# The low-order subtractions of expert weights: from GpSimd and VectorE to VectorE alone

**Profile.** How to read it: one execution, slowest core, us unless ns; L and a number is a source line. 1 busy time by engine, 2 the same in 40 slices (tenths; PEclk the granted TensorE clock), 3 DMA queues, 4 the chain that set the end, 5 groups by cost and what they waited for, 6 DMA issues and landing times.

```text
span 766.8 us, 12034 instructions
## 1 busy us (share of the span) xinstructions
PE 719.1 (94%) x3154; PEld 583.3 (76%) x3154; DVE 600.0 (78%) x1055; ACT 214.9 (28%) x304; POOL 129.4 (17%) x59
## 2 busy tenths in 40 slices
PE   8999999999988999799998899998987979999897
PEld 7788888888866887688886688886765757788675
DVE  6866554777698879887769887678999989777894
ACT  4232222112233124311223312132352433113320
POOL 0000000000044003410004400004515245000450
PEclk9999999999998999899999899999898999999899
DMA  7386522490035404450004540004664656100000
GB/s 247 111 343 245 193 109 68 149 359 29 28 137 185 158 27 137 152 190 27 27 27 137 187 155 27 27 27 141 214 233 137 207 183 195 72 27 27 28 15 27
DMA packets 33089, 96.14 MB, mean 125 GB/s; under 512 B 3377, under 2 KB 6450, under 8 KB 31154
## 3 DMA queue, kind: packets, MB, share of 16 engines
q1 hardware_dynamic: 18816, 70.79, 26.4%
q10 hardware_dynamic: 14258, 25.19, 9.7%
HBM read 79.19 MB, written 16.78 MB: 125 GB/s over the span
## 4 chain that ended last, share of the span: by engine, by line
PE 66%; DVE 20%; issue 10%; DVEq 3%; DMA 1%; SPq 0%; ACT 0%
PE bank L748 21%; PE bank L750 21%; PE bank L749 21%; DVE w_lo L550 4%; DVE row L661 3%; PE bank L821 3%; DVE late L661 3%; DVE row L667 3%; DVE hid_split L550 2%; DVE early L634 1%; DVE row L634 1%; DVEq L188 1%; DMA l_raw<-l_w 1%; DVE late L667 0%; DVEq L634 0%
## 5 line engine op out<-in xcount | busy, mean ns | idle before, releaser
L748 PE MATMUL bank<-w_hi,x_split 128*128 128x512 f32 x512 | 211.8, 414 | 18.9 <-DVE w_lo L550 18.9
L750 PE MATMUL bank<-w_hi,x_split 128*128 128x512 f32 x512 | 205.2, 401 | 0.0
L749 PE MATMUL bank<-w_lo,x_split 128*128 128x512 f32 x512 | 205.1, 401 | 0.0
L386 ACT ACTIVATE early<-early 128x512 f32<-128x512 f32 x64 | 40.4, 632 | 397.4 <-DVE early L634 397.4
L748 PEld LDWEIGHTS bank<-w_hi,x_split 128*128 128x128 f32 x512 | 99.5, 194 | 40.7 <-DVE w_lo L550 18.6
L277 POOL TENSOR_TENSOR w_lo<-raw_late,w_hi 128x1024 fp32r<-128x1024 f32 x42 | 111.9, 2686 | 75.2 <-ACT w_hi L405 75.2
L748 PE MATMUL bank<-w_hi,hid_split 128*128 128x512 f32 x256 | 104.6, 409 | 18.0 <-DVE hid_split L550 18.0
L750 PEld LDWEIGHTS bank<-w_hi,x_split 128*128 128x128 f32 x512 | 99.3, 194 | 22.4
L749 PEld LDWEIGHTS bank<-w_lo,x_split 128*128 128x128 f32 x512 | 99.5, 194 | 19.1
L277 POOL TENSOR_TENSOR w_lo<-raw,w_hi 128x1024 fp32r<-128x1024 f32 x7 | 16.9, 2410 | 537.1 <-ACT w_hi L405 537.1
L750 PE MATMUL bank<-w_hi,hid_split 128*128 128x512 f32 x256 | 103.7, 405 | 0.0
(11 more groups left out here) (94 smaller groups left out, 753.8 us busy)
## 6 DMA issues: line engine op xcount, KB each, us to landing
raw<-l_w SPq DMA_DIRECT2D x54, 512.0 KB, 4.9
raw_late<-l_w SPq DMA_DIRECT2D x42, 512.0 KB, 4.1
bias<-l_b SPq DMA_DIRECT2D x8, 1280.0 KB, 7.0
out<-late ACTq DMA_DIRECT2D x32, 256.0 KB, 2.4
xg<-x_t SPq DMA_DIRECT2D x7, 1024.0 KB, 4.9
x_scratch<-xg ACTq DMA_DIRECT2D x7, 1024.0 KB, 4.8
x<-x_scratch ACTq DMA_DIRECT2D x16, 256.0 KB, 2.8
early<-x_scratch ACTq DMA_DIRECT2D x16, 256.0 KB, 2.8
```

What stands on the lines that cost most here:

```text
L386: nc.scalar.activation(act_up[:, :], pre[:, :], ACT.Silu).then_inc(silu_ready, 1)
L748: nc.tensor.matmul(dst, still_hi, moving_hi, start=first, stop=False)
L749: nc.tensor.matmul(dst, still_hi, moving_lo, start=False, stop=False)
L750: return nc.tensor.matmul(dst, still_lo, moving_hi, start=False, stop=last)
```

**Starting point.**

| what | value |
|---|---|
| time, median of three executions | 769.32 us (767.29 to 769.41) |
| span of the profiled execution | 766.8 us |
| PE busy | 719.1 us (94%) |
| DVE busy | 600.0 us (78%) |
| ACT busy | 214.9 us (28%) |
| POOL busy | 129.4 us (17%) |
| w_lo subtractions by DVE (L550) | 47, least 1215 ns, median 1220 ns, most 3379 ns |
| w_lo subtractions by POOL (L277) | 49: 42 from `raw_late`, 7 from `raw` |
| chain that ended last, by engine | PE 66%, DVE 20%, issue 10%, DVEq 3%, DMA 1% |

**Computes.**

```python
x = x + _L0_cond_ref(x, cond_8, W_base, b_base, As, Bs)
# second layer
expert = jnp.argmax(opcode_onehot, axis=-1)
up = jnp.einsum('bsd,bhd->bsh', x, W_up[expert]) + b_up[expert][:, None, :]
gate = jnp.einsum('bsd,bhd->bsh', x, W_gate[expert]) + b_gate[expert][:, None, :]
hidden = jax.nn.silu(up) * gate
out = jnp.einsum('bsh,bdh->bsd', hidden, W_down[expert]) + b_down[expert][:, None, :]
x = x + out
```

**Patch.** All low parts of weights are made by VectorE; GpSimd's loop over the steps is gone. At a change of expert, chunks 0 to 4 ("early") are made in the run's last step and chunks 5 to 11 ("rest") in the next run's first step, spread in ones and twos between VectorE's other operations. In such a step twelve of the sixteen block transposes stand behind the last gate product; in the other steps all stay where they were. ScalarE's conversions are ordered alike. The first run's weights use four raw buffers in place of six, and the loops over the groups of the first layer are written out on ScalarE and VectorE. The semaphores and the table's word are renamed and recoded to match.

```diff
-DV = 5
-PL = CHUNKS - DV
+EARLY = 5
+REST = CHUNKS - EARLY
 RING = 6
+FIRST_RING = 4
...
+            def wait_converted(c, runs_done):
+
+                if c < EARLY:
+                    sp.wait_ge(raw_early_free, runs_done * EARLY + (c + 1))
+                else:
+                    sp.wait_ge(raw_rest_free, runs_done * REST + (c + 1 - EARLY))
...
-            for c in range(RING):
+            for c in range(FIRST_RING):
...
-            def step(s):
-
-                word = entry(pool, T_WORD, s, 255)
-                with pool.If(word % 2 > 0):
-                    for c in range(DV, CHUNKS):
-                        pool.wait_ge(w_hi_ready, word // 16 * CHUNKS + (c + 1))
-                        nc.gpsimd.tensor_tensor(chunk(w_lo, c), raw_chunk(c), chunk(w_hi, c).bitcast(F32), ALU.subtract)\
-                          .then_inc(late_ready, 1)
-                        if c > DV:
-
-                            pool.wait_ge(late_ready, (s - 1) * PL + (c - DV))
-                            pool.sem_inc(late_free, 1)
-                    pool.wait_ge(late_ready, s * PL)
-                    pool.sem_inc(late_free, 1)
-                with pool.Else():
-                    pool.sem_inc(late_ready, PL)
-
-            pool.wait_ge(table_ready, 1)
-            with pool.Fori(1, B) as s:
-                step(s)
...
+            def weights_high(run_before, index, chunks):
+
+                for c in chunks:
+
+                    act.wait_ge(raw_loaded[c], run_before * 16 + (64 if c < FIRST_RING else 16))
+
+                    if c < UG:
+                        act.wait_ge(ug_used, (index - 1) * UG + (c + 1))
+                    else:
+                        act.wait_ge(down_used, (index - 1) * DN + (c + 1 - UG))
+                    nc.scalar.activation(chunk(w_hi, c), raw_chunk(c), ACT.Copy)\
+                      .then_inc(hi_early_ready if c < EARLY else hi_rest_ready, 1)
+
+            def work(s, n, run, new, ends, first=False, last=False):
+
+                def rest(chunks):
+                    if new:
+                        weights_high(run - 1, s, chunks)
+
+                def early(chunks):
+                    if ends:
+                        weights_high(run, s + 1, chunks)
+
+                rest(range(EARLY, UG))
+                early(range(0, 1))
                 silu(s, 0, not first)
+                early(range(1, 2))
+                rest(range(UG, UG + 2))
                 if first:
 
                     for m, stores in enumerate((3, 4, 2)):
...
                     hidden_high(s - 1, 1)
                 if not last:
                     x1_high(s + 1, 1 - n, used=not first)
+                early(range(2, EARLY))
+                silu(s, 1, True)
+                rest(range(UG + 2, UG + 3))
+                hidden_high(s, 0)
+                rest(range(UG + 3, CHUNKS))
+
...
+            def weight_low(c, whole, early_done, rest_done):
+
+                if c < EARLY:
+                    dve.wait_ge(hi_early_ready, early_done * EARLY + (c + 1))
+                    subtract(chunk(w_lo, c), whole, chunk(w_hi, c)).then_inc(early_ready, 1)
+                else:
+                    dve.wait_ge(hi_rest_ready, rest_done * REST + (c + 1 - EARLY))
+                    subtract(chunk(w_lo, c), whole, chunk(w_hi, c)).then_inc(rest_ready, 1)
+
+            def free_raw(c, early_index, rest_index):
+
+                if c < EARLY:
+                    dve.wait_ge(early_ready, early_index * EARLY + (c + 1))
+                    dve.sem_inc(raw_early_free, 1)
+                else:
+                    dve.wait_ge(rest_ready, rest_index * REST + (c + 1 - EARLY))
+                    dve.sem_inc(raw_rest_free, 1)
...
-            def low_parts(run, index, chunks):
-
-                for c in chunks:
-                    dve.wait_ge(w_hi_ready, run * CHUNKS + (c + 1))
-                    w_low(c, raw_chunk(c))
-                    if c > chunks[0]:
-
-                        dve.wait_ge(w_ready, index * DV + (PL + c))
-                        dve.sem_inc(raw_free, 1)
-                dve.wait_ge(w_ready, index * DV + (PL + chunks[-1] + 1))
-                dve.sem_inc(raw_free, 1)
-
-            def step(s, n, start=None, last=False):
-
-                word = entry(dve, T_WORD, s, 255)
-                run = dve.snap(word // 16)
-
+            def work(s, n, run, new, ends, start=None, last=False):
+
+                def rest(chunks):
+                    if new:
+                        for c in chunks:
+                            weight_low(c, raw_chunk(c), run, run)
+                        for c in chunks:
+                            free_raw(c, s, s)
+
+                def early(chunks):
+                    if ends:
+                        for c in chunks:
+                            weight_low(c, raw_chunk(c), run + 1, run)
+                        for c in chunks:
+                            free_raw(c, s + 1, s)
+
+                if start != 0 and not new:
+                    dve.sem_inc(rest_ready, REST)
+                if not last and not ends:
+                    dve.sem_inc(early_ready, EARLY)
                 dve.wait_ge(x1_loaded[n], (s - n) * 8 + 16)
-                if start is None:
-                    dve.wait_ge(result_ready, s - 1)
-
                 turn_x1(s, n, range(0, 4))
                 add_bias(s, 0, pre, run, wait_bias=True)
-                turn_x1(s, n, range(4, 12))
+                if not new and not ends:
+                    turn_x1(s, n, range(4, 12))
+                rest(range(EARLY, EARLY + 2))
+                early(range(0, 2))
                 if start != 0:
                     hidden_low(s - 1, 1)
 
...
                 gated(s, 0)
                 if not last:
                     x1_low(s + 1, 1 - n)
-
-                if not last:
-                    with dve.If(word // 2 % 2 > 0):
-                        with dve.If(word // 4 % 2 > 0):
-                            low_parts(run + 1, s + 1, range(0, 4))
-                    with dve.Else():
-                        dve.sem_inc(w_ready, DV)
+                rest(range(EARLY + 2, UG))
+                early(range(2, 3))
                 add_bias(s, 2, pre, run)
-                turn_x1(s, n, range(12, QUADS))
+                rest(range(UG, UG + 2))
+                early(range(3, 4))
+                if not new and not ends:
+                    turn_x1(s, n, range(12, QUADS))
                 if start != 0 and not last:
                     finish(s - 1, 1 - n)
                 hidden_low(s, 0)
-
-                def last_quarter():
-                    dve.wait_ge(h_ready, s * 2 + 1)
-                    add_bias(s, 3, gate, run)
-                    gated(s, 1)
-                    residual(s, n, run)
-
+                rest(range(UG + 2, CHUNKS))
+                early(range(4, EARLY))
+                dve.wait_ge(h_ready, s * 2 + 1)
+                add_bias(s, 3, gate, run)
+                gated(s, 1)
+                if new or ends:
+                    turn_x1(s, n, range(4, QUADS))
+                residual(s, n, run)
                 if last:
-                    last_quarter()
                     finish(s - 1, 1 - n)
+
...
```

More of the change, by code:

```diff
@@ L50 @@
 QUAD = 32
-QUADS = (P // QUAD) ** 2
+NQ = P // QUAD
+QUADS = NQ * NQ
 T_SAMPLE, T_WORD, T_EXPERT = 0, B, 2 * B
@@ L158, in program @@
         bias_loaded = sem("bias_loaded")
-        w_hi_ready, raw_free, late_free = sem("w_hi_ready"), sem("raw_free"), sem("late_free")
-        w_ready, late_ready, ug_used, down_used = sem("w_ready"), sem("late_ready"), sem("ug_used"), sem("down_used")
+        hi_early_ready, hi_rest_ready = sem("hi_early_ready"), sem("hi_rest_ready")
+        raw_early_free, raw_rest_free = sem("raw_early_free"), sem("raw_rest_free")
+        early_ready, rest_ready = sem("early_ready"), sem("rest_ready")
+        ug_used, down_used = sem("ug_used"), sem("down_used")
+        x1_turned = sem("x1_turned")
         x1_loaded = [sem(f"x1_loaded{n}") for n in range(2)]
@@ L165, in program @@
         t_done, hid_hi_ready, hid_lo_ready = sem("t_done"), sem("hid_hi_ready"), sem("hid_lo_ready")
-        x1_turned, resid_ready, result_ready = sem("x1_turned"), sem("resid_ready"), sem("result_ready")
+        resid_ready, result_ready = sem("resid_ready"), sem("result_ready")
         stored = [sem(f"stored{n}") for n in range(2)]
@@ L222, in _ @@
             load_x(4, 1, 1)
[L223 to L228, removed]
+            for c in range(FIRST_RING, CHUNKS):
+                wait_converted(c - FIRST_RING, 0)
+                load_chunk(first, c, c % FIRST_RING, chunk(raw, c % FIRST_RING))
+                if c in (6, 8):
+                    g = 5 + (c - 6) // 2
                     load_x(g, g % XB, g // XB)
@@ L234, in _ @@
                 expert = entry(sp, T_EXPERT, 1, E - 1)
-                sp.wait_ge(raw_free, CHUNKS)
+                sp.wait_ge(raw_early_free, EARLY)
+                sp.wait_ge(raw_rest_free, REST)
```

(130 more changed lines are left out.)

**Forecast.** VectorE was taken to bound the changes of expert: some 13 us of stretching removed, 8.5 us of subtractions added, about 1 us given back, leaving 3.5 to 4 us, times seven about 26 us; 743 us expected, range 729 to 759.

**After the run.** The edit cost 14.7% of the run time.

The kernel after takes 881.47 us (880.3 to 882.54) against 768.79 us before on the same chip, a ratio of 1.147 with a 95% interval of 1.1455 to 1.1486. It is slower by about 113 us.

A forecast was written before the change was run, and what follows sets the result against it.

The forecast's parts named there:

- The first layer, with four raw buffers, should keep its time, and so should the steps between changes.: Outside the changes of expert: no time gained or lost, with four ordinary steps at 69.10 us and TensorE busy throughout.
- Moving the block transposes behind the last product shortens the way to TensorE's next operand but adds no work.: In steps at a change of expert: late transposes bring TensorE's next operand sooner, with no added work; no size given.
- VectorE bounds the changes, and stretching beside GpSimd is part of why.: Around a change: VectorE busy 40.62 of 44.0 us, with some 13 us per change from operations stretched while GpSimd subtracts.
- That leaves 3.5 to 4 us per change, times seven about 26 us.: At the seven changes of expert: the gain left from 4.5 us less VectorE work after about 1 us given back.
- the predicted range: Whole kernel time: 729 to 759 us, with 743 us expected.
- the sum: VectorE's work per change: some 13 us of stretching removed, 8.5 us of subtractions added, net about 4.5 us less.
- what the waits give back: VectorE at a change: waits for its own writes and some for ScalarE's high parts lose about 1 us of gain.
- The strongest way to end slower: At changes, stretching mostly in VectorE's slack: 4.2 us more per change, about 798 us; chance of slower overall 0.07.

**Why the prediction was wrong.**

The main cause is the size of VectorE's code. In the change each of its two steps in the loop became four copies, one for each way in which a step can start or end a run, and this took the loop's body from 224 to 619 instructions. At the loop's turn and at the branch past three copies VectorE stood still (1.94 and 2.81 us in one turn of the loop, 4.43 and 2.81 in another) while instructions were brought in, and that cost 86 of the 113 us: with one copy a step and small branches, and the same operations in the same order, the kernel took 795.84 us in place of 881.47. The kernel before with nothing but dead instructions in that loop (620 in its body) went from 769 to 849 us in its one execution, so it needs no other part of the change. The Trainium skill, "Runtime: NRT & Kernel Launch", section "Instruction fetch mechanics", says that instructions are streamed in blocks of 16 KiB and that a taken branch out of the blocks at hand forces a fetch by DMA before the engine goes on. The traces agree in kind: 99 more packets in the instruction queue after the change, at a mean of 0.89 MB / 109 = 8.2 KB.

The second cause is the place of the block transposes, 45.7 us. The change put twelve of the sixteen that turn a sample's residual at the end of each step at a change of expert. With one copy of each step on VectorE and ScalarE the kernel took 749.92 us with all transposes in their old places, and 795.63 us with the twelve at the end.

Taken away one after the other, each measured as a whole kernel: 881.5 us after; 795.8 us with one copy of the step on VectorE; 795.6 us with one copy on ScalarE too; 749.9 us with the transposes in their old places as well, which leaves the move of the subtractions and the small edits to the first layer; 768.6 us before. This is one order of several: four copies with the transposes in their old places were not tried, so the share of each part in another order is not known.

TensorE's granted clock went along. Over the profiled executions it was 0.96 before, 0.91 after and 0.995 in the kernel of 749.9 us, and the same 3154 matmuls kept TensorE busy for 719.1, 747.4 and 701.7 us. No run separates the clock from the waits that let TensorE rest.

Point by point:

- **"The first layer, with four raw buffers, should keep its time, and so should the steps between changes."** This is the step that failed first. The first layer kept it within about 1.5 us, but four ordinary steps went from 69.1 to 77.2 us. I counted the operations that a step executes and not the instructions that it jumps over, and so put this term at nothing. The full diff has the four copies.
- **"Moving the block transposes behind the last product shortens the way to TensorE's next operand but adds no work."** No work, but a wait. ScalarE's next load of a sample waits for the last transpose, and the new run's high parts stand behind that load in ScalarE's order. I followed VectorE's order alone and did not ask who waits for the thing that was moved. With three high parts put ahead of that wait, and the transposes still late, 19.9 us came back; with the transposes in their old places, 45.7, while VectorE's waits for high parts that ScalarE makes fell by 35.9 us.
- **VectorE bounds the changes, and stretching beside GpSimd is part of why.** Right. A subtraction that took up to 3.38 us beside GpSimd takes 1.21 to 1.23 us in all 96 cases, and a gate product 0.69 us. The Trainium skill, "SBUF — State Buffer", section "SBUF: two separate sides", has a VectorE operation with two SBUF inputs and a GpSimd operation that reads SBUF shut each other out of a shared pair of ports; the lengths before (2.78 to 3.38 us beside GpSimd's subtractions of 2.4 to 2.9 us) agree.
- **"That leaves 3.5 to 4 us per change, times seven about 26 us."** Without the two causes above the gain has the right sign and is smaller: 749.92 against 768.55 us is 18.6 us, or 2.7 per change, and one change alone went from 44.0 to 41.25 us. That kernel's time lies in the predicted range, but it is not the kernel that the prediction was about. VectorE's work was sized about right: 600.0 to 565.4 us busy, 4.9 us less per change where the sum had 4.5. The mis-sized term is what the waits give back, put at about 1 us: VectorE's waits for its own subtractions are 28.1 us in that kernel, 4.0 per change, against 11.0 or 1.6 before. So 2.4 us per change came back, and 4.9 less 2.4 is 2.5 of the 2.7 us measured.
- **The strongest way to end slower**, that 8.5 us of new subtractions go onto the path and only 4.3 us come off it, giving 798 us, is not what happened: without the two causes above the kernel is faster, not slower. That the kernel with one copy of each step and late transposes takes 796 us is a coincidence of numbers.

**What to carry to other kernels.**

Code that a branch jumps over is not free: here dead instructions in a loop, and nothing else, cost 80 us of 769. Before writing a loop's step out in variants, compare the loop's instruction count before and after, engine by engine, and look for idle time put down to issue and for packets in the instruction queue. Small branches around the parts that differ ran the same operations in the same order here, 85.6 us faster than four copies. When an operation is moved later, look for every engine that waits for it, and for what stands behind that wait in the other engine's order.

**What the runs showed of the hardware.**

- A loop body of 390 instructions on VectorE was brought in again at every turn (78 packets in the instruction queue, 3.3 us at the longest, 21 us in all), one of 304 was not (13 packets). Whether the count or where the body lies in memory decides between them was not tried.
- ScalarE's loop of 262 instructions cost no more than one of 158 that the runs could tell (795.84 and 795.63 us).
- A single stand while instructions come in took 1.94 to 4.43 us on VectorE in the two turns of the loop that were followed, far more than the 0.06 us that the branch itself shows in the chain.
